# Graph network kernel: source rows of passes 1 to 3 in two buffers, closing steps one gap earlier, residual chunks of pass 3 in two buffers

## What was changed

The block rows of passes 1 to 3 get a second buffer, and a load goes into the two by turns; the load after the next is issued where the next one was. The second buffer lies over the region that the hidden layer's rows use in pass 0's network, so its first load is issued when that network is done. The closing steps are done in gaps 41 to 45 where they were in 42 to 46. In pass 3 the residual rows of chunk r+1 are loaded ahead of the stores of chunk r (they already had two halves of a buffer).

```diff
-    CLOSING = {i: 2 for i in range(NSP - 6, NSP - 1)}
+    CLOSING = {i: 2 for i in range(NSP - 7, NSP - 2)}
...
+        with nc.sbuf_tensor("hbuf1", [P, BLOCKS, HALVED * D], F32R) as hbuf1:
+            hbufs = (hbuf, hbuf1)
...
-        s_rl = [sem(f"s_rl{i}") for i in range(2)]
+        s_rl = [[sem(f"s_rl{u}_{i}") for i in range(2)] for u in range(2)]
...
                 load_own(sp, a, fast[a], 1, ORDER1[1])
+                if a == 3:
+                    load_residual(sp, x1_d, 3, fast[3], 0, ORDER1[0])
                 for r, c in enumerate(ORDER1):
                     if r + 2 <= NCH:
                         load_own(sp, a, fast[a], r + 2, ORDER1[r + 2])
-                    if a == 3:
-                        load_residual(sp, x1_d, 3, fast[3], r, c)
+                    if a == 3 and r + 1 <= NCH:
+                        load_residual(sp, x1_d, 3, fast[3], r + 1, ORDER1[r + 1])
                     store_rows(sp, a, fast[a], r, c)
...
-                wait(act, s_step, (n - 1) * BLOCKS + l1)
+                wait(act, s_step, (n - 2) * BLOCKS + l1)
...
-                act.dma_start(hbuf[:, l0:l1, :].bitcast(F32), parts[(a - 1) % 2][(b0 + l0) * P:(b0 + l1) * P, :].rearrange(
-                    "(b p) d -> p b d", p=P)).then_inc(s_rl[e], 16)
+                act.dma_start(hbufs[n % 2][:, l0:l1, :].bitcast(F32), parts[(a - 1) % 2][(b0 + l0) * P:(b0 + l1) * P, :].rearrange(
+                    "(b p) d -> p b d", p=P)).then_inc(s_rl[n % 2][e], 16)
...
-                if bl in (FRONT - 1, BLOCKS - 1) and n + 1 < 3 * ND * DLOADS:
-                    load_rows(n + 1, bl // FRONT, stored_by)
+                if bl in (FRONT - 1, BLOCKS - 1) and n + 2 < 3 * ND * DLOADS:
+                    load_rows(n + 2, bl // FRONT, stored_by)
...
             load_block(1)
+            for e in range(2):
+                load_rows(1, e, (mlps, MORDER, STORES[0]))
...
-                        ahead = (k // BLOCKS + 1) // (ND * DLOADS) + 1 > a
+                        ahead = (k // BLOCKS + 2) // (ND * DLOADS) + 1 > a
...
-                    pe.wait_ge(s_rl[bl // FRONT], (n + 1) * 16)
+                    pe.wait_ge(s_rl[n % 2][bl // FRONT], (n // 2 + 1) * 16)
...
-                                            hbuf[:, bl, e * D + h * P:e * D + (h + 1) * P],
+                                            hbufs[n % 2][:, bl, e * D + h * P:e * D + (h + 1) * P],
```

More of the change, by code:

```diff
@@ L577, in step_of, with rows_loaded @@
             return ((a - 1) * ND + d) * NB + b
+        def rows_loaded(a, u, e):
+            fed = a * STEP + sum(CLOSING.values())
+            loads = 2 + (fed + BLOCKS - ((BLOCKS if e else FRONT))) // BLOCKS
+            return 16 * len(range(u, loads, 2))
         def stored(eng, s, per):
@@ L885, in general @@
                     if a < 3:
-                        for e in range(2):
-                            act.wait_ge(s_rl[e], (a * ND * DLOADS + 2 - e) * 16)
+                        for u in range(2):
+                            for e in range(2):
+                                act.wait_ge(s_rl[u][e], rows_loaded(a, u, e))
                 act.wait_ge(gx["go"], a + 1)
```

## What the kernel has to compute

```python
src, dst = (edge_index[0], edge_index[1])
agg = jax.ops.segment_sum(x[src], dst, num_segments=x.shape[0])
h = agg + x
h1 = h @ W1 + b1
...
out = jax.nn.relu(h1 @ W2 + b2)
...
norm = dinv[src] * dinv[dst]
def layer(h, W, b):
    h = h @ W.T
    msg = h[src] * norm[:, None]
    agg = jax.ops.segment_sum(msg, dst, num_segments=n)
    return jax.nn.relu(agg + b)
h = layer(x, W1, b1)
h = layer(h, W2, b2)
h = layer(h, W3, b3)
...
x = _layernorm(x + _L0_gnn_ref(...), axis=-1)
x = _layernorm(x + _L1_gnn_ref(...), axis=-1)
```

## Baseline

| what | value |
|---|---|
| time before, median of 3 (lowest to highest) | 2658.21 us (2651.41 to 2666.01) |
| the profiled execution's own time, its span | 2672.67 us, 2670.9 us |
| busy over the span: PE / POOL / DVE / ACT | 84% / 63% / 45% / 42% |
| gathers of passes 1 to 3 on POOL (L803) | 1152, 1098.0 us busy, 953 ns mean |
| dense steps of passes 1 to 3 on PE (L1275) | 1052.1 us busy, 94.3 us idle before |
| DMA share, PE busy, 1350 to 1450 us (pass 1) | 0.90, 97.36 us of 100 |
| DMA share, PE busy, 2050 to 2150 us (end of pass 2) | 0.80, 78.45 us of 100 |
| first gather of pass 1, last gather of pass 3 | at 1079.5 us, at 2637.0 us |

### One profiled run, no edit

The page is one execution under the profiler, slowest core; times in us unless marked ns, Lnnn a source line. Parts: engine busy times, 40 slices in busy tenths (PEclk is TensorE's granted clock), DMA queues, the critical chain, the costliest instruction groups (busy, mean ns, idle before and its releaser), DMA issues.

```text
span 2670.9 us, 37106 instructions
## 1 busy us (share of the span) xinstructions
PE 2242.3 (84%) x12426; PEld 1652.9 (62%) x12426; DVE 1209.0 (45%) x3288; ACT 1108.6 (42%) x1676; POOL 1670.9 (63%) x1796
## 2 busy tenths in 40 slices
PE   3357888998878889899999789899987898999875
PEld 2124555666555778677777567677765666777653
DVE  6877777676676667113131340222222403232334
ACT  0458733343321555444444334444443343444320
POOL 5556767677673000677767647777775577777743
PEclk9569899999998999899999999999998999999987
DMA  4778888888864798889898988899998888988963
GB/s 130 240 267 264 285 281 293 280 294 293 288 227 137 257 331 299 261 299 323 298 316 294 300 278 267 270 310 306 316 311 289 264 272 275 300 294 296 301 226 112
DMA packets 400879, 730.48 MB, mean 274 GB/s; under 512 B 42967, under 2 KB 209943, under 8 KB 394787
## 3 DMA queue, kind: packets, MB, share of 16 engines
q0 software_dynamic: 86256, 250.72, 29.4%
q1 hardware_dynamic: 159731, 245.54, 26.7%
q10 hardware_dynamic: 154688, 231.65, 25.7%
HBM read 596.95 MB, written 130.77 MB: 272 GB/s over the span
## 4 chain that ended last, share of the span: by engine, by line
PE 56%; DMA 19%; DVE 12%; issue 6%; POOL 2%; ACT 2%; DVEq 2%; SPq 1%; ACTq 0%
PE ps L1275 30%; DMA hbuf<-parts_d 12%; PE ps L1167 6%; PE ps L1111 5%; PE ps L1177 4%; PE ps L1140 4%; DMA xs<-x_d 3%; DMA xs<-in_x_dram 3%; PE ps L1122 2%; DVE vreg L1501 2%; POOL ring L803 2%; PE ps L1259 2%; DVE vreg L1486 1%; PE ps L1129 1%; DVEq L1438 1%
## 5 line engine op out<-in xcount | busy, mean ns | idle before, releaser
L803 POOL DMA_INDIRECT ring<-table_d,idx x1152 | 1098.0, 953 | 495.0 <-issue 343.5
L1275 PE MATMUL ps<-wide,hbuf 128*128 128x512 f32 x4116 | 1052.1, 408 | 94.3 <-DMA hbuf<-parts_d 83.4
L1275 PEld LDWEIGHTS ps<-wide,hbuf 128*128 128x128 f32 x4116 | 769.8, 194 | 320.9 <-DMA hbuf<-parts_d 99.7
L984 ACT CAST wide<-abuf 128x1024 fp32r<-128x1024 uint8 (+1 forms) x588 | 553.4, 942 | 653.2 <-PE ps L1275 649.8
L803 POOL DMA_INDIRECT ring<-in_x_dram,idx x576 | 557.6, 968 | 279.7 <-issue 166.7
L1434 DVE TENSOR_TENSOR acc<-acc,ps 128x256 f32 x216 | 90.7, 420 | 584.6 <-PE ps L1122 569.8
L1111 PE MATMUL ps<-ring,hot 128*32 128x256 f32 x3456 | 251.5, 412 | 45.0 <-DVE place L1448 16.3
L1140 PE MATMUL ps<-wide,hbuf 128*128 128x512 f32 x784 | 242.2, 436 | 38.8 <-DMA hbuf<-parts_d 33.5
L1592 DVE SCALAR_TENSOR_TENSOR vreg<-ps,dinv,bias_bc 128x256 f32<-128x256 f32 (+1 forms) x147 | 64.5, 480 | 457.6 <-PE ps L1177 457.6
L1501 DVE TENSOR_TENSOR vreg<-vreg,ps 128x300 f32 x448 | 208.0, 464 | 88.9 <-PE ps L1129 44.6
L1129 PE MATMUL ps<-vreg 128*128 128x300 bf16 x448 | 143.1, 323 | 104.8 <-DVE vreg L1501 95.8
(11 more groups left out here) (162 smaller groups left out, 1736.2 us busy)
## 6 DMA issues: line engine op xcount, KB each, us to landing
hbuf<-parts_d ACTq DMA_DIRECT2D x84, 1024.0 KB
abuf<-ad_d ACTq DMA_DIRECT2D x63, 1024.0 KB
hbuf<-parts_d ACTq DMA_DIRECT2D x84, 768.0 KB
hbuf<-parts_d SPq DMA_DIRECT2D x196, 256.0 KB
parts_d<-vreg SPq DMA_DIRECT2D x72, 512.0 KB, 6.5
h_d<-ureg SPq DMA_DIRECT2D x23, 1024.0 KB
ureg<-h_d POOLq DMA_DIRECT2D x23, 1024.0 KB, 8.1
ad_d<-vreg SPq DMA_DIRECT2D x28, 800.0 KB, 4.5
```

Source lines behind the costliest of these rows:

```text
L803: pool.indirect_dma_start(out=ring[:, i % slots, j, :], out_offset=None, in_=table[0:N, :], in_offset=at).then_inc(g["rows"][i % slots], 16)
L984: act.copy(wide[:, k % 2, 0:ns, :], one_block(abuf[n % 2][:, 0:ns, :], n % DLOADS, bl)).then_inc(s_wide, 1)
L1275: ins = pe.matmul(ps[:, 2 + 4 * q + h, 0:(n1 - 4 * q) * P].rearrange("p (s n) -> p s n", n=P), hbuf[:, bl, e * D + h * P:e * D + (h + 1) * P],
```

## Forecast, written ahead of the run

GpSimd's gathers were taken to bound the passes, leaving 87 us to win (79.4 full ring, some 8 behind the last gather). Less 40% for busy DMA engines, about 52 us: 2606 us, range 2580 to 2640.

## On the chip

Run time went down by 2.8%.

The changed kernel took 2585.14 us (median of 4 runs, 2575.28 to 2589.72) against 2662.11 us (2651.41 to 2668.39) for the kernel before on the same chip: a ratio of 0.9718, 95% interval 0.9693 to 0.9743. The profiled execution has a span of 2585.8 us against 2670.9; the one before was 10.6 us above its kernel's median, the one after 2.5.

The account below looks back on a forecast made before the run.

Parts of the forecast that it names:

- GpSimd needs about 1441 us for its gathers and the gaps between them: Passes 1 to 3: 1098.0 us of gathers plus 342.9 us between them, of 1592 us, untouched by the change.
- Nearly all waits for source rows go: TensorE's 82.8 us of waits for source rows, up to 7.6 us each, should nearly all go with the second buffer.
- The early residual removes most of the 34.3 us: Pass 3: ScalarE hands strips over late because residual chunks load late; loading early removes most of TensorE's 34.3 us wait.
- The bound is 87 us: Most that can be won: 79.4 us of GpSimd's full ring plus some 8 us behind the last gather.
- 40% of the bound is lost: Near the end of each run of passes, DMA engines busy at 0.8 to 0.9 cost 40% of the 87 us.
- TensorE's savings, about 110 us, are cut off by GpSimd: Where GpSimd runs without a stop, TensorE only waits for gathers instead, so its about 110 us are not all won.
- The other way: Earlier loads collide with stores and gathers; turns and gathers come later, some 25 us in all: 2683 us; slower 0.04.

## Looking back

### Why the prediction was right, and which term was wrong

The main cause of the gain is the second buffer of source rows. With it alone, the closing steps and the residual left as they were, the kernel took 2601.39 us, a ratio of 0.9782 out of the 0.9718 of the whole change; TensorE's 83.4 us of waits for source rows were gone, and GpSimd, which had stood before a full ring for 79.4 us because TensorE was behind, stood there for 7.5. The early load of the residual rows gives the rest: 0.9952 by itself, and 0.9776 against 0.9718 when it alone is taken out. Moving the closing steps gives nothing that can be measured (0.97, 0.9661 to 0.974, with them put back).

The prediction was faster, 2606 us in a range of 2580 to 2640; measured were 2585, near the lower end, a gain of 77 us where 52 were forecast. That it still lies in the range is in part luck: in the profiled executions the three passes lost 97.8 us, and 97.8 us off the 2658 that the forecast started from would be 2560. The rest went into differences between executions: pass 1 began 12.8 us later in the execution profiled after, and the one before was 8.1 us further above its median. Step by step:

- *GpSimd needs about 1441 us for its gathers and the gaps between them, whatever the change does.* It held: 1448 us after.
- *Nearly all waits for source rows go, since a load gets a whole block of steps more.* It held: no such wait is left, though a row load took up to 19.2 us from issue to landing (median 8.2).
- *The early residual removes most of the 34.3 us in which TensorE waits for strips (its sums of gathered rows, which ScalarE copies).* This failed. Over the three passes the wait is 39.0 us. In pass 3, the only one that loads the residual, it fell from 27.5 to 17.4 us, and to 15.7 with the early residual alone: less than half went. ScalarE still waited 116.8 us in the layer norm for VectorE (134.4 before). The residual helped elsewhere too: with it alone the full ring of pass 3 fell from 27.9 to 11.9 us. In passes 1 and 2 the strips' wait rose, from 3.2 and 4.2 us to 10.8 each, by something that a second buffer of rows uncovered. ScalarE's copies of the strips stand in one sequence with its other work, and in the fourth dense run it now stands before the count matrices (`abuf`), and then in the issue of a row load (L985), which took up to 5.64 us (3.71 before) where the median is 0.37. The chain of the changed kernel near the end of pass 1 (start us, us, what) shows both ahead of the strips:

```profile
1512.76 16.98 DMA abuf<-ad_d
...
1529.85 1.91 ACTq L985
1531.76 1.53 issue
...
1533.34 0.38 ACT strips L856
...
1533.77 1.22 PE ps L1135 x4
```

  ScalarE waited 4.39 us for `abuf` there and the issue took 3.39; TensorE waited 5.71 us for the strips. The other long wait, 5.75 us near the end of pass 2, has the same two ahead of it (3.06 and 4.76 us). ScalarE waited 15.5 us for `abuf` in all; the five kernels profiled with the second buffer have 11.7 to 21.0 us of it, the three without it none.

- *The bound is 87 us: 79.4 in which GpSimd's ring is full and some 8 behind the last gather.* The first was sized well (77.9 came), the second too small (14.5), and the two turns of pass (GpSimd's wait for the last store of the table), taken as fixed, gave 12.3 more. The gathers and the gaps between them took 6.9 back, 5.0 of it for 17 more gaps of 0.3 us, as 17 waits for the ring fewer stood between two gathers.
- *40% of the bound is lost, because the DMA engines are busy at 0.8 to 0.9 near the end of a pass and the fourth dense run asks for rows faster.* This is the term that failed, worth some 35 us; next to nothing was lost, as the ring was full for 1.5 us. The mean share was read as if little room were left. Cut finer it says something else. The kernel before, 10 us at a time, at the end of pass 1 (stretch, its length, then busy us and number of instructions of PE, PEld, DVE, ACT, POOL, then granted clock of TensorE, DMA share, GB/s):

```profile
1500.00:1510.00 10.00, 10.00 (x54) 7.52 (x53) 2.26 (x5) 3.99 (x7) 6.10 (x7) 0.86 1.05 377
1510.00:1520.00 10.00, 4.87 (x25) 3.49 (x21) 3.01 (x7) 3.37 (x7) 7.35 (x8) 0.99 0.87 278
1520.00:1530.00 10.00, 10.00 (x53) 7.63 (x54) 3.79 (x9) 3.65 (x7) 2.63 (x4) 0.84 0.70 237
1530.00:1540.00 10.00, 2.59 (x10) 1.76 (x10) 0.37 (x1) 1.86 (x3) 5.16 (x6) 0.84 1.00 315
1540.00:1550.00 10.00, 9.95 (x49) 6.99 (x48) 3.64 (x8) 3.65 (x7) 3.40 (x4) 0.82 0.63 210
```

  and the changed kernel in the same stretch of its own time:

```profile
1500.00:1510.00 10.00, 8.26 (x46) 6.25 (x45) 2.09 (x5) 3.72 (x8) 7.56 (x9) 0.83 1.05 388
1510.00:1520.00 10.00, 8.99 (x50) 6.01 (x49) 3.34 (x8) 3.53 (x7) 7.56 (x9) 1.00 1.05 388
1520.00:1530.00 10.00, 6.95 (x44) 4.88 (x44) 4.31 (x11) 3.68 (x8) 7.57 (x9) 1.00 1.06 379
1530.00:1540.00 10.00, 6.23 (x17) 5.09 (x18) 1.11 (x2) 3.17 (x4) 7.56 (x9) 0.66 1.06 367
1540.00:1550.00 10.00, 10.00 (x61) 7.86 (x60) 4.16 (x9) 4.30 (x6) 7.56 (x9) 1.00 0.86 291
```

  Before, TensorE and the DMA engines took turns from 1510 us on: from 1530 to 1540 us TensorE worked 2.59 us while the engines were full at 1.00, and in the ten microseconds on either side it worked practically all the time while their share was 0.70 and 0.63. With one buffer a load can only be asked for once the rows that it overwrites are used up, so here the engines ran short while TensorE worked. The same swing stands at the end of pass 2 (from 2030 to 2070 us PE 4.89, 9.87, 3.23 and 9.15 us of ten, the share 0.97, 0.60, 0.97 and 0.60), and 63.4 of the 79.4 us of full ring fell into the ends of the three passes (1500 to 1640, 2040 to 2180 and 2530 to 2671 us). It does not run through the passes: over all three, in slices of 10 us, TensorE was busy for 8.7 us where the share was 1.0 or more and 9.0 elsewhere. After, they are full at 1.05 and 367 to 388 GB/s through four such slices, and POOL is busy 7.56 us in every one of them, its full pace. The limit that the prediction feared exists in this stretch (TensorE has gaps there too), but it costs far less than the taking of turns did. The Trainium skill, "DMA: Bandwidth & Descriptors", section Specifications, gives about 358 GB/s as a core's limit at the memory, as half of a stack's 716. This kernel runs on one core, and the rows show 388: the measurement decides, and 358 was no ceiling here.

- *TensorE's savings, about 110 us, are cut off by GpSimd.* Half right. TensorE's idle time in the passes fell by 63 us (180 to 117, the lengths of the passes less PE's busy time). But its busy time fell as well, by 35 us (1415.0 to 1380.3) for the same instructions (by 15 to 38 from kernel to kernel, as the last section tells), at a granted clock of 0.97, 0.97 and 0.95 in place of 0.95, 0.95 and 0.93. That the gathers alone set the passes now is not so: with one gather in eight left out the passes lost 38 us after the change and 44 before it, out of some 180 us less for GpSimd.

The other way, that the earlier loads collide with stores and gathers and each turn of pass comes later, did not come: the table's stores did become slower (6.8 us at the median instead of 4.4), but the turns became shorter.

Left open is why the turns of pass got shorter by 12 us. They did so too with the buffer alone (14.2 and 12.3 us against 20.7 and 20.6), with the closing steps put back (14.8 and 15.1) and with the residual put back (15.4 and 11.8), and little with the residual alone (19.4 and 17.4), so it is the buffer's doing. That TensorE comes to the last group with less behind it fits: with one gather in eight left out, so that GpSimd is there earlier, the two turns took 52.0 us after the change and 48.3 before it. But no run isolates it.

### What to carry to other kernels

A DMA share of 0.9 that is a mean over stages does not say that a deeper buffer will find no room: cut it into slices of one load's length, and see whether the DMA engines idle while the consumer works and the consumer idles while they work. Where they took turns here, at the ends of the passes, the second buffer gave back both halves. To size the gain, add up the idle time of the engine that runs nearly without a stop (here GpSimd) by what ends it, and look for two parts that meet at one place, as the row loads and the residual did behind the last gather of pass 3, where neither alone gained over 2.3 us and both together 14.5. Over the whole of pass 3 the two nearly add up: 19.2 us with the buffer alone, 19.6 with the residual alone, 41.6 with both.

### What the runs showed of the hardware

A wait costs TensorE more than its length. These are two lines of the timeline of the kernel before, around one wait for source rows (start us, us, instruction; in brackets the idle time before):

```profile
1528.01 4.01 PE L1275 MATMUL ps<-wide,hbuf 128*128 128x512 f32 x16
1539.43 2.07 PE L1275 MATMUL ps<-wide,hbuf 128*128 128x512 f32 x4 [7.41 <-DMA hbuf<-parts_d]
```

Ahead of the wait sixteen matmuls took 4.01 us, 0.25 each; after 7.41 us without work four took 2.07, 0.52 each, and the granted clock was 0.84 from 1530 to 1540 us and 0.82 in the next ten, a mix of the two levels of 2.4 and 1.2 GHz. Over the three passes TensorE's busy time was 1415.0 and 1403.4 us in the two kernels with one buffer and all gathers, and 1377.5 to 1388.4 in the four with two, for the same instructions: a second price of 15 to 38 us. That the waits for source rows are all of it is not shown, as the two kernels with one buffer have the same waits (83.4 and 85.2 us) and differ by 11.6 us.

With fuller DMA engines (a share of 0.91, 0.91 and 0.84 in the three passes instead of 0.88, 0.87 and 0.79) single transfers were slower. From 1080 to 2586 us a store of table rows (`table_d`) took 6.8 us at the median from issue to landing instead of 4.4, and a store of block rows (`parts_d`) 8.8 instead of 6.8. The Trainium skill, "DMA: Bandwidth & Descriptors", section "Issuing engines are not separate DMA queues", says that transfers issued by different engines run on the same 16 DMA engines and interleave; these stores are issued by SyncE and the row loads by ScalarE, and the trace agrees in so far as the stores became slower when only the loads were issued otherwise (6.3 us for table rows with the buffer alone). Even so the turns of pass, which wait for such stores, became shorter.
